# Edge counts of a graph layer: a tile-major one-hot matrix as TensorE weights in place of as the moving operand

## What was changed

`hot` is laid out [128, 64 tiles, 1088 columns]. DVE makes it one tile at a time: 64 `tensor_scalar` compares of the 1088 tile numbers with a constant. TensorE takes 128 columns of one tile of `hot` as weights (9 groups, the last of 64 columns) and a single column of ones as the moving operand, so that each product is one column of `cnt`, already with the columns on the partitions; 576 such matmuls, unrolled. DVE copies the sums to `cnt`. The loop on ScalarE, the stores and loads of the counts in DRAM and the constant `iota_h` go. In the rank loop, TensorE (moving operand) and DVE (second input of the multiplication) read `hot` for 32 columns with the tile innermost as before, which is now a step of 1088 elements (2176 bytes) from element to element.

```diff
-        hot = sb("hot_tiles", [P, ROWS, TILES], F16)
+        hot = sb("hot_tiles", [P, TILES, ROWS], F16)
 # SyncE
-                for it in turns(sp, UNITS // 2):
-                    for u in range(2):
-                        n = it * 2 + u
-                        sp.wait_ge(S["r_cnt"], n + 3)
-                        sp.dma_start(A["cnt"][bass.ds(n, 1), :], cnt_row[:, u, :]).then_inc(S["r_cst"][u], 16)
...
-                sp.dma_start(cnt[:, 0:FULL, :], cv[0:FULL * P, :].rearrange("(g p) t -> p g t", p=P)).then_inc(S["r_cld"], 16)
-                sp.dma_start(cnt[0:REST, FULL, :], cv[FULL * P:ROWS, :]).then_inc(S["r_cld"], 16)
 # ScalarE
-                        nc.scalar.copy(cnt_row[:, u, :], ps[0:1, u, :]).then_inc(S["r_cnt"], 1)
 # VectorE
-                with dve.Fori(0, UNITS) as n:
-                    nc.vector.tensor_tensor(hot[:, bass.ds(n * UNIT, UNIT), :],
-                                            tile_c[:, bass.ds(n * UNIT, UNIT)].unsqueeze(2).broadcast_to([P, UNIT, TILES]),
-                                            iota_h[:, :].unsqueeze(1).broadcast_to([P, UNIT, TILES]),
-                                            ALU.is_equal).then_inc(S["r_hot"], 1)
+                for t in range(TILES):
+                    nc.vector.tensor_scalar(hot[:, t, :], tile_c[:, :], float(t), None, ALU.is_equal).then_inc(S["r_hot"], 1)
+                dve.wait_ge(S["r_cps"], 1)
+                link(nc.vector.tensor_copy(cnt[:, 0:FULL, :].rearrange("p g t -> p (g t)"), ps[:, 0, 0:FULL * TILES]))
+                nc.vector.tensor_copy(cnt[0:REST, FULL, :], ps[0:REST, 0, FULL * TILES:GROUPS * TILES]).then_inc(S["r_cnt"], 1)
...
-                        nc.vector.tensor_tensor(prod[:, :], ps[:, u, :], hot[:, bass.ds(n * UNIT, UNIT), :].rearrange("p c t -> p (c t)"),
+                        nc.vector.tensor_tensor(prod[:, :].rearrange("p (c t) -> p c t", t=TILES), ps[:, u, :].rearrange("p (c t) -> p c t", t=TILES), hot[:, :, bass.ds(n * UNIT, UNIT)].rearrange("p t c -> p c t"),
                                                 ALU.mult).then_inc(S["r_rank"], 1)
 # TensorE
-                        for c in range(4):
-                            ins = nc.tensor.matmul(ps[:, u, c * 512:(c + 1) * 512], ones[:, :],
-                                                   hot[:, bass.ds(n * UNIT + c * 8, 8), :].rearrange("p c t -> p (c t)"),
-                                                   start=True, stop=True)
+                for t in range(TILES):
+                    pe.wait_ge(S["r_hot"], t + 1)
+                    for g in range(GROUPS):
+                        r = P if g < FULL else REST
+                        ins = nc.tensor.matmul(ps[0:r, 0, g * TILES + t:g * TILES + t + 1], hot[:, t, g * P:g * P + r], ones[:, 0:1],
+                                               start=True, stop=True)
+                ins.then_inc(S["r_cps"], 1)
...
-                            nc.tensor.matmul(ps[:, u, w], before[:, :], hot[:, bass.ds(n * UNIT + c * 8, 8), :].rearrange("p c t -> p (c t)"),
+                            nc.tensor.matmul(ps[:, u, w], before[:, :], hot[:, :, bass.ds(n * UNIT + c * 8, 8)].rearrange("p t c -> p c t"),
                                              start=True, stop=False)
```

More of the change, by code:

```diff
@@ L100, in ranks_stage @@
         src_i = sb("src_i", [P, ROWS], I32)
-        iota_h = sb("iota_h", [P, TILES], F16)
         tile_c = sb("tile_c", [P, ROWS], F16)
-        hot = sb("hot_tiles", [P, ROWS, TILES], F16)
+        hot = sb("hot_tiles", [P, TILES, ROWS], F16)
         ones = sb("ones_r", [P, P], F16)
@@ L117, in ranks_stage @@
         aux = sb("aux", [2, 2, UW], F16)
-        cnt_row = aux[0:1, :, :]
         flat = raw[:, :, :, :].rearrange("p a g c -> p (a g c)")
@@ L134, in _ @@
                 sp.dma_start(raw[0:REST, 2, FULL, :], v[FULL * P:ROWS, :]).then_inc(S["e_load"], 16)
-                for it in turns(sp, UNITS // 2):
-                    for u in range(2):
-                        n = it * 2 + u
-                        sp.wait_ge(S["r_cnt"], n + 3)
-                        sp.dma_start(A["cnt"][bass.ds(n, 1), :], cnt_row[:, u, :]).then_inc(S["r_cst"][u], 16)
-                for u in range(2):
-                    sp.wait_ge(S["r_cst"][u], 16 * (UNITS // 2))
-                cv = A["cnt"].rearrange("n (c t) -> (n c) t", t=TILES)
-                sp.dma_start(cnt[:, 0:FULL, :], cv[0:FULL * P, :].rearrange("(g p) t -> p g t", p=P)).then_inc(S["r_cld"], 16)
-                sp.dma_start(cnt[0:REST, FULL, :], cv[FULL * P:ROWS, :]).then_inc(S["r_cld"], 16)
                 sp.wait_ge(S["r_part"], 1)
@@ L206, in _ @@
                 nc.vector.tensor_copy(T.iota_f[:, :], T.iota_i[:, :])
-                nc.vector.tensor_copy(iota_h[:, :], T.iota_i[:, 0:TILES])
                 dve.wait_ge(S["e_load"], 16 * 6)
@@ L259, in _ @@
                 pe.sem_inc(S["r_rank"], 2)
-                pe.sem_inc(S["r_cnt"], 2)
                 pe.wait_ge(S["consts"], 7)
@@ L270, in _ @@
                 pe.wait_ge(S["r_trfree"], 3)
[L271 to L275, removed]
-                        for c in range(4):
-                            ins = nc.tensor.matmul(ps[:, u, c * 512:(c + 1) * 512], ones[:, :],
-                                                   hot[:, bass.ds(n * UNIT + c * 8, 8), :].rearrange("p c t -> p (c t)"),
-                                                   start=True, stop=True)
-                        ins.then_inc(S["r_cps"], 1)
-                pe.wait_ge(S["r_cld"], 32)
-                pe.wait_ge(S["r_cnt"], UNITS + 2)
+                for t in range(TILES):
[5 more added lines that the diff above has]
+                ins.then_inc(S["r_cps"], 1)
+                pe.wait_ge(S["r_cnt"], 1)
                 for g in range(GROUPS):
@@ L1644, in gps_layer @@
         passing = []
-        for name in ("r_cnt r_cld r_part r_ast r_rank r_cps r_raw r_tr r_trfree r_hot r_tot r_start r_carry "
+        for name in ("r_cnt r_part r_ast r_rank r_cps r_raw r_tr r_trfree r_hot r_tot r_start r_carry "
                      "r_bound r_bfree r_rps r_place kw xn_done tr_free tr_done var rstd half act_free neg_done "
@@ L1650, in gps_layer @@
             passing.append(S[name])
-        for name, n in (("x_ld", 2), ("r_cst", 2), ("r_ald", 2), ("scat", 2), ("yn_st", BLK),
+        for name, n in (("x_ld", 2), ("r_ald", 2), ("scat", 2), ("yn_st", BLK),
                         ("s_sc", 4), ("sh_st", 2), ("s_w", 2), ("s_rows", 4), ("xt_st", 2), ("h_st", 2), ("n_xt", 2), ("gath", GRING)):
@@ L1719 @@
     A["h"] = nc.dram_tensor("h_dram", (N, D), F32).ap()
-    A["cnt"] = nc.dram_tensor("cnt_dram", (ROWS // 32, 32 * TILES), F16).ap()
     A["aux"] = nc.dram_tensor("aux_dram", (2, ROWS // 32, 32 * TILES), F16).ap()
```

## The program it belongs to

```python
x, src, dst, edge_weight = ...        # (8192, 512); 139264 edges
xn = layernorm(x)
h = xn @ gnn_weight.T
msgs = edge_weight[:, None] * h[dst]
gnn = segment_sum(msgs, src, num_segments=8192)
x = x + gnn + linear_attention(xn)
return x + moe(layernorm(x))
```

## The kernel as it stood

| | |
|---|---|
| time, median of three | 4501.63 us |
| profiled execution, time | 4500.71 us |
| its span | 4499.0 us |
| PE / DVE / ACT / POOL busy in the span | 85% / 60% / 14% / 58% |
| last stage-1 scatter on POOL starts / DVE's last instruction of stage 1 starts | 301.56 / 296.61 us |
| 128 scatters of stage 1 on POOL (L184) | 124.5 us busy, 972 ns each, 40.5 us idle by issue |
| granted TensorE clock, 20 to 100 us / 100 to 300 us | 0.70 to 0.81 / 0.50 |

### Profiler output for the unedited kernel

How to read it: one execution, slowest core, us unless ns; L and a number is a source line. 1 busy time by engine, 2 the same in 40 slices (tenths; PEclk the granted TensorE clock), 3 DMA queues, 4 the chain that set the end, 5 groups by cost and what they waited for, 6 DMA issues and landing times. The chain is left out here.

```text
span 4499.0 us, 58032 instructions
## 1 busy us (share of the span) xinstructions
PE 3806.5 (85%) x12105; PEld 1906.3 (42%) x12106; DVE 2711.4 (60%) x5579; ACT 642.2 (14%) x1116; POOL 2615.3 (58%) x2629
## 2 busy tenths in 40 slices
PE   5869999887888659888899889898799994888886
PEld 2114444444444333333333333333455552677775
DVE  7875544443444358787888878788444446755554
ACT  5002111111111110000000000000011111144443
POOL 0667777777777727777777777777000003166564
PEclk7559999899998879999999999999899997999999
DMA  0021111111111037777777777777211113177776
GB/s 17 5 67 39 48 58 29 39 48 29 57 29 54 24 88 229 221 227 226 227 225 223 229 224 226 224 223 226 75 61 56 61 59 124 39 131 123 124 125 99
DMA packets 262594, 521.55 MB, mean 116 GB/s; under 512 B 75047, under 2 KB 112679, under 8 KB 260110
## 3 DMA queue, kind: packets, MB, share of 16 engines
q0 software_dynamic: 157440, 375.68, 32.7%
q1 hardware_dynamic: 104974, 144.21, 9.4%
HBM read 414.60 MB, written 105.11 MB: 116 GB/s over the span
## 5 line engine op out<-in xcount | busy, mean ns | idle before, releaser
L872 POOL DMA_INDIRECT rows<-h_dram,idx x1152 | 1114.0, 967 | 377.1 <-issue 257.5
L959 PE MATMUL sums<-rows,onehot 128*128 128x512 f32 x2304 | 1124.7, 622 | 168.4 <-DMA rows<-h_dram,idx 99.3
L546 POOL DMA_INDIRECT recs_dram<-rec,place_i x960 | 936.8, 976 | 307.5 <-issue 307.4
L906 DVE TENSOR_TENSOR y<-y,sums 128x512 f32 x1152 | 792.0, 687 | 201.0 <-PE sums L959 84.9
L959 PEld LDWEIGHTS sums<-rows,onehot 128*128 128x128 f32 x2304 | 405.4, 193 | 871.6 <-DVE onehot L887 443.0
L887 DVE TENSOR_SCALAR onehot<-iota_f,dw 128x128 f32<-128x128 f32 x1157 | 414.7, 359 | 0.0
L1043 POOL TENSOR_TENSOR rstd<-mv,half 128x4 f32<-128x4 f32 x16 | 16.2, 1011 | 525.0 <-DVE mv L1064 525.0
L1468 POOL DMA_INDIRECT out<-w,ids x136 | 215.9, 1587 | 129.0 <-DMA out<-w,ids 86.2
L1050 ACT ACTIVATE pr<-logit 128x32 f32<-128x32 f32 x16 | 3.7, 229 | 1806.9 <-DVE logit L1094 1806.9
L1176 PE MATMUL up<-tT,w 128*128 128x512 f32 x512 | 253.0, 657 | 0.0
L1457 POOL DMA_INDIRECT dst_w<-yn_dram,ids x136 | 134.7, 990 | 198.4 <-DVE part_r L1503 87.4
(11 more groups left out here) (288 smaller groups left out, 4987.3 us busy)
## 6 DMA issues: line engine op xcount, KB each, us to landing
xin<-in_x SPq DMA_DIRECT2D x18, 1024.0 KB, 8.0
rows<-h_dram,idx POOLq DMA_INDIRECT x1152, 3.7
recs_dram<-rec,place_i POOLq DMA_INDIRECT x1088
qT_sb<-qT_dram SPq DMA_DIRECT2D x65, 256.0 KB, 4.0
xs<-in_x SPq DMA_DIRECT2D x65, 256.0 KB, 5.0
qT_dram<-qT SPq DMA_DIRECT2D x16, 1024.0 KB, 3.9
h_dram<-h_sb SPq DMA_DIRECT2D x16, 1024.0 KB, 5.4
yn_dram<-dst_w SPq DMA_DIRECT2D x64, 256.0 KB, 2.1
```

The costliest lines, as they stand in the source:

```text
L546: pool.indirect_dma_start(out=A["recs"][:, :], out_offset=bass.IndirectOffsetOnAxis(ap=T.place[:, c:c + 1], axis=0), in_=T.rec[:, c, :], i ...
L872: pool.indirect_dma_start(out=rows[:, slot, :], out_offset=None, in_=A["h"][:, :], in_offset=bass.IndirectOffsetOnAxis(ap=idx[:, u, c:c + ...
L906: nc.vector.tensor_tensor(y[:, t, :], y[:, t, :], sums[:, s % ARING, :], ALU.add).then_inc(S["n_y"], 1)
L959: ins = nc.tensor.matmul(sums[:, s % ARING, :], onehot[:, s % ARING, :], rows[:, s % GRING, :], start=True, stop=True)
```

## Expected

VectorE was taken to bound stage 1: one-hot writes first, then multiply and reduce, TensorE close behind. Counts gain 42 us, strided reads cost 17, of which GpSimd hides a few, leaving 13: about 30 us faster, 4471 us, range 4450 to 4531.

## On the chip

The edit hardly moved the run time (-0.22%).

| | before | after |
|---|---|---|
| time, median | 4501.35 us | 4492.25 us |
| lowest to highest | 4496.16 to 4505.24 (13 runs) | 4486.59 to 4496.58 (13 runs) |
| profiled execution, time / span | 4500.71 / 4499.0 us | 4494.78 / 4493.1 us |

The ratio is 0.9978, 95% interval 0.997 to 0.9985: faster, by 9 us or 0.2% by the medians, where 30 us were forecast.

The account below looks back on a forecast made before the run.

Parts of the forecast that it names:

- Where the change acts: Stage 1 runs by itself at the head of the kernel, so what it gains or loses moves the end.
- The gain of the counts: First half of stage 1: counts ready at 55 to 71 us instead of 104.6, 34 to 50 us gained, say 42.
- the 0.053 that the prediction read from the old trace: Count phase: each TensorE load with short matmul takes 0.053 us, about 31 us in all if TensorE sets the pace.
- the bound of 0.73: Count phase: 64 VectorE compares of 1088 elements take at most 0.73 us each, at most 47 us in all.
- The cost of the strided reads: Rank loop: reading at a 2176-byte step lengthens VectorE's multiply by 0.5 us, 17 us over 34 units.
- The same cost on TensorE: Rank loop: both engines read the one-hot matrix at 2176 bytes; the sum counted only the multiply's growth, 0.5 us.
- eight matmuls of 0.6 us: Rank loop: TensorE's work per unit, put close behind VectorE's multiply plus reduce of 4.6 us.
- The opposite forecast: Rank loop: strided elements cost two, multiply 4.4 us, TensorE's strided matmuls 1.1 each; ends about 4529 us; chance of slower 0.33.
- the main forecast: Whole kernel: 42 us gained less 13 lost, about 30 us faster, 4471 us; chance of faster 0.58.
- the scatters on GpSimd would hide a few us of a longer loop: End of stage 1: scatters end 5 us behind VectorE, so they hide a few of the loop's 17 us; net loss 13.

## Looking back

### Why the prediction was partly right and missed the size

The main cause of the small gain: reading the one-hot matrix with a step of 2176 bytes made VectorE's multiply of the rank loop 1.30 us longer (2.29 to 3.59), and the loop's 33 intervals 42 us longer in all, out of 51 us that the new counts had gained. TensorE's matmuls on the same matrix grew nearly as much, to 5.95 us a unit of 32 columns. With a dense copy of each unit for both engines, made by ScalarE, and the new counts kept, the multiply took 2.29 us again and the kernel 4451.8 us, where the change alone takes 4492.3 and the kernel before 4501.4.

- Where the change acts. It was forecast that stage 1 stands by itself at the head, so that its gain moves the end. It does: with dense reads for both engines stage 2 started at 252.0 us, 52.6 earlier than in the kernel before, and the kernel was 50 us faster by the medians (46 by the ratio).
- The gain of the counts, forecast as 34 to 50 us, say 42. It was 52.5 us, a little above the range and 10 above the value used, because TensorE set the pace at 0.050 us for a load and a short matmul, near the 0.053 that the prediction read from the old trace, and the way to the next matmul after the last one took only about a microsecond. Compares of 0.36 us were well below the bound of 0.73. This miss was on the good side and by luck hid a part of the next one.
- The cost of the strided reads, forecast as 0.5 us a multiply and 17 us in all. This is the term that failed: it measured 1.30 us a multiply and 42 us. It was scaled from a cast of f32 to integers that reads with a step of 12 bytes and took 0.88 us, set beside 0.73 for a dense pass over as many elements (the row shown for that is an integer shift; the dense cast took 0.73 too). That is (0.88 - 0.73)/1088, 0.14 ns an element. With a step of 2176 bytes the multiply lost (3.594 - 2.292)/2048 = 0.64 ns an element, so the row with the 12-byte step was no measure for it. From which step between the two the cost sets in no run shows.
- The same cost on TensorE, which the sum left out: it says that both engines read with the large step and then lets only the multiply grow. With dense reads on VectorE alone, TensorE's strided matmuls held the loop at 5.95 us a unit, against 4.94 in the kernel before. So even a multiply that grew by only 0.5 us would have left the loop 33 us longer, and not 17. The forecast took TensorE for eight matmuls of 0.6 us, which is 4.8 and above VectorE's 4.6; the recorded durations overlap, and the matmuls started 0.54 us apart, 4.3 us a unit.
- The opposite forecast, that each strided element costs two and the kernel ends 28 us slower (its terms, 34 x 2.1 less 42, give 29), was also off, about as far on the other side for VectorE: 1.6 times, 3.59 us a multiply where it said 4.4 and the main forecast 2.8. For TensorE it was near: strided matmuls started their successors after 0.95 us instead of 0.54, where it said 1.1, and took 5.9 us a unit with the others, just behind VectorE's 6.2. No run shows the factor of two that its sum uses; what they showed in its place is the 1.6 times on the multiply, and 0.95 for 0.54 us on the matmul.
- That the scatters on GpSimd would hide a few us of a longer loop was right: 5.8 us, where 4 were put in. The stretch from the last multiply to stage 2 shrank by that, since VectorE and not GpSimd now ends the stage.
- The two bounds were nearly equal, so undoing one did little: with dense reads on TensorE alone the kernel took 4487.7 us, 5 below the change and within its interval, and the loop stayed at 6.25 us a unit; with dense reads on VectorE alone, 4475.6 us and 5.95 a unit, TensorE's pace.

The net was 9 us by the medians (ratio interval 0.997 to 0.9985), 14.2 us by the start of stage 2. The loads that open stage 3, before and after, in the view of their tile (ns min/median/max, first and last start us):

```profile
L352 SPq DMA_DIRECT2D sorted<-recs_dram x1: 378/378/378, 1585.6 to 1585.6; - x1
```

```profile
L324 SPq DMA_DIRECT2D sorted<-recs_dram x1: 377/377/377, 1574.4 to 1574.4; - x1
```

Here the gain is 11.2 us, and at the end of the span 5.9. In the traces of these two kernels and of the four variants stage 2 took 1279 to 1284 us and the part from stage 3 on 2911 to 2919, with nothing changed there; the kernel after lies at the top of both (1284.0 and 2918.7), the kernel before lower (1281.0 and 2913.4), which is the loss after stage 1 in these two traces. The medians of 13 runs also show about 5 us less than the stage gained. Why the rest is longer behind the change is not shown.

### What to carry to other kernels

A layout that makes one pass over a matrix cheap is paid for at every later pass that reads it the other way: count these passes on every engine that makes them, and take the price per element from a row with a step of the same kind, or allow for 1.6 times on VectorE and 0.95 for 0.54 us on a 512-column TensorE matmul, as here. Where two engines bound a loop within some per cent of each other, undoing the slow part on one gives only the difference to the other, so look for one repair for both; here an idle engine that packs each unit once, at 3.7 us under a loop of 4.85, was worth 40 us.

### What the runs showed of the hardware

An f16 operand at a step of 2176 bytes cost the multiply 0.64 ns an element (3594 against 2292 ns for 2048) and the 512-column matmul 0.41 us (1017 against 606 ns), and a step of 2192 bytes was no better (3760 and 1057 ns). Where between 12 and 2176 bytes the cost sets in, no run here shows. ScalarE's copies at 2176 bytes took 3.7 us for 2048 elements; its dense copies of 2048 elements in the kernel before, of f32 from PSUM on one partition, took 1.85 us.

These times did not follow TensorE's granted clock as the traces record it. Windows of 140 to 200 us in the rank loop, of the kernel before, the kernel after, the run with both reads dense and the run with dense reads on VectorE alone, in this order (busy us and count of PE, PEld, DVE, ACT, POOL; granted clock; DMA share; GB/s):

```profile
140.00:160.00 20.00, 18.21 (x35) 3.33 (x34) 18.50 (x9) 0.00 (x0) 15.37 (x16) 0.50 0.03 3
160.00:180.00 20.00, 17.44 (x34) 3.28 (x33) 18.51 (x9) 0.00 (x0) 14.79 (x16) 0.50 0.03 3
180.00:200.00 20.00, 17.58 (x33) 3.22 (x33) 18.48 (x9) 0.00 (x0) 15.32 (x16) 0.50 0.04 3
```

```profile
140.00:200.00 60.00, 57.82 (x78) 7.81 (x77) 56.61 (x20) 0.00 (x0) 45.47 (x48) 0.50 0.03 2
```

```profile
140.00:200.00 60.00, 53.59 (x100) 9.93 (x99) 56.41 (x26) 44.99 (x14) 45.18 (x49) 1.00 0.04 3
```

```profile
140.00:200.00 60.00, 60.00 (x82) 8.22 (x81) 46.16 (x22) 37.12 (x11) 45.48 (x48) 1.00 0.03 3
```

The record gives 0.50 in the first two and 1.00 in the others. The dense matmuls took 606 ns at 0.50 and 603 at 1.00, the strided ones 1017 at both, and the 576 pairs of weight load and short matmul of the new counts 28.6 us at 0.50 to 0.52 (kernel after) and at 1.00 (both reads dense). So the recorded level made no difference to these times. Whether the engine ran at the level that the record gives, no run here shows.
